# A stack of four graph layers on one core: bias rows copied into the PSUM banks by ScalarE instead of added by a matmul, and the self part of the first two layers accumulated in PSUM

## The edit

- The bias rows are loaded in f32, each spread over all 128 partitions (`bias_rows`, eleven DMAs), instead of being split in two and held in rows 0 and 1. ScalarE copies the row, times 64, into the PSUM bank ahead of each biased product (`bias`), and all matmuls of that product then accumulate (`first=False`). The matmul of ones and bias is gone.
- In stage a the scores move to the columns 384 to 511 of bank a1 (`u_a`). ScalarE writes zeros there after each use, and the three products accumulate onto them. The transposed attention goes to bank a0.
- ScalarE writes the self part, scaled by the attention's diagonal without the division by the row sum, into bank a1; the product with attention accumulates onto it. `self_part`, `ctx_a`, `r_den_a` and `diag_a` are gone. The norm reads bank a1, undivided, with an epsilon of 1e-12 times the square of the row sum.
- At the start TensorE writes into banks a1 and c1 once. The orders, first periods, places of the weight splits and counts of the matmuls without use are others.

```diff
-                ops = [(ones2[:, :], bias_hl[:, m, :])]
+                ops = []
                 for c in (0, 1):
                     ops += [(th[:, c, :], w_hi[:, m, c, :]), (th[:, c, :], w_lo[:, m, c, :])]
-                product(bank[:, 0:D], ops, last=False)
+                product(bank[:, 0:D], ops, first=False, last=False)
...
-                        pe.wait_ge(*self_ready.at(g - 1, 2))
+                        pe.wait_ge(*attn_ta_ready.at(g - 1, 2))
                     turned(a0, lambda c: node_a[:, c * 128:(c + 1) * 128]).then_inc(ta_done[g], 1)
                     yield
                     pe.wait_ge(*hta_hi_ready.at(g, k))
+                    if l or g:
+                        pe.wait_ge(*u_zeroed.at(g, k - 1))
...
                     if l == 0 and g:
-                        pe.wait_ge(*ctx_a_ready.at(g - 1, 2))
-                    product(a1[:, 0:128], [(hta_hi[:, c, :], hta_hi[:, c, :]) for c in range(CHUNKS)], last=False)
+                        pe.wait_ge(*scaled_a_ready.at(g - 1, 2))
+                    product(u_a, [(hta_hi[:, c, :], hta_hi[:, c, :]) for c in range(CHUNKS)], first=False, last=False)
...
                     pe.wait_ge(*attn_a_ready.at(g, k))
-                    pe.wait_ge(*hr_ready.at(g, k))
-                    nc.tensor.transpose(a1[:, 0:128], attn_a[:, :], ident[:, :]).then_inc(ata_done[g], 1)
+                    pe.wait_ge(*self_ready.at(g, k))
+                    nc.tensor.transpose(a0[:, 0:128], attn_a[:, :], ident[:, :]).then_inc(ata_done[g], 1)
                     yield
                     pe.wait_ge(*attn_ta_ready.at(g, k))
-                    product(a1[:, 0:D], [(attn_ta[:, 1 - i, :], sides[:, i, :]) for i in range(2)]).then_inc(ctx_a_done[g], 1)
+                    product(a1[:, 0:D], [(attn_ta[:, 1 - i, :], sides[:, i, :]) for i in range(2)], first=False).then_inc(ctx_a_done[g], 1)
...
                     act.wait_ge(*hs_done.at(g, k))
-                    act.wait_ge(*diag_ready.at(g, k))
-                    nc.scalar.activation(self_part[:, :], a0[:, 0:D], ACT.Copy, scale=diag_a[:, :]).then_inc(self_ready[g], 1)
+                    act.wait_ge(*d_sum_ready.at(g, k))
+                    act.wait_ge(*hr_ready.at(g, k))
+                    nc.scalar.activation(a1[:, 0:D], a0[:, 0:D], ACT.Copy, scale=d_sum[:, :]).then_inc(self_ready[g], 1)
...
+            def bias(bank, n, g, done):
+                if g == 0:
+                    i = 0 if n < 3 else 1 if n < 6 else 2
+                    act.wait_ge(bias_loaded[i], 16 * (3, 3, len(BIASED) - 6)[i])
+                    act.wait_ge(banks_opened, 1)
+                copy(bank[:, 0:D], bias_rows[:, n, :], scale=W_SCALE).then_inc(done[g], 1)
+
+            def biases_a(g):
+                for l in range(2):
+                    k = l + 1
+                    act.wait_ge(*hta_lo_ready.at(g, k))
+                    bias(a0, 3 * l, g, bias_a_set)
+                    yield
+                    act.wait_ge(*neg_max_ready.at(g, k))
+                    bias(a1, 3 * l + 1, g, bias_a_set)
+                    yield
+                    act.wait_ge(*expo_a_ready.at(g, k))
...
+                    copy(u_a, zeros[:, :]).then_inc(u_zeroed[g], 1)
+                    yield
+                    act.wait_ge(*hl_ready.at(g, k))
+                    bias(a0, 3 * l + 2, g, bias_a_set)
+                    yield
...
                     dve.wait_ge(*den_a_ready.at(g, k))
-                    V.reciprocal(r_den_a[:, :], den_a[:, :]).then_inc(r_den_a_ready[g], 1)
-                    yield
-                    dve.wait_ge(*d_sum_ready.at(g, k))
-                    dve.wait_ge(*r_den_a_ready.at(g, k))
-                    V.scalar_tensor_tensor(diag_a[:, :], d_sum[:, :], INV_W, r_den_a[:, :], op0=ALU.mult, op1=ALU.mult)\
-                        .then_inc(diag_ready[g], 1)
+                    V.scalar_tensor_tensor(den_eps[:, :], den_a[:, :], 1e-12, den_a[:, :], op0=ALU.mult, op1=ALU.mult)\
+                        .then_inc(den_eps_ready[g], 1)
                     yield
                     dve.wait_ge(*ctx_a_done.at(g, k))
-                    dve.wait_ge(*self_ready.at(g, k))
-                    V.scalar_tensor_tensor(ctx_a[:, :], a1[:, 0:D], r_den_a[:, :], self_part[:, :], op0=ALU.mult, op1=ALU.add)\
-                        .then_inc(ctx_a_ready[g], 1)
-                    yield
-                    dve.wait_ge(*ctx_a_ready.at(g, k))
-                    yield from moments("a", g, k, ctx_a[:, :])
-                    add_eps("a", g, k, 1e-12)
+                    yield from moments("a", g, k, a1[:, 0:D])
+                    dve.wait_ge(*mean_ready["a"].at(g, k))
+                    dve.wait_ge(*den_eps_ready.at(g, k))
+                    V.tensor_tensor(var_eps["a"][:, :], mean_var["a"][:, 1:2], den_eps[:, :], ALU.add)\
+                        .then_inc(var_eps_ready["a"][g], 1)
                     yield
...
-                    V.scalar_tensor_tensor(scaled_a[:, :], ctx_a[:, :], mean_var["a"][:, 0:1], norms[:, 2 * l, :],
+                    V.scalar_tensor_tensor(scaled_a[:, :], a1[:, 0:D], mean_var["a"][:, 0:1], norms[:, 2 * l, :],
                                            op0=ALU.subtract, op1=ALU.mult).then_inc(scaled_a_ready[g], 1)
```

More of the change, by code:

```diff
@@ L15 @@
 W_STAGES = 4
+BIASED = (0, 1, 2, 3, 4, 5, 8, 11, 12, 15, 16)
 ORDER = {
[L19 to L23, removed]
+    "pe": "yyacbwwwwcwwxccaxxcaccccxxxcxayybxxawbwcbyyyyyyyywdbcwwwxxcxxacxxcxccacccbxcxyybyyybay",
+    "act": "cqeaeebcwecwcwcppppngbpbagfmmmbeximbeciaiencwinccjejbjwccwpccpppbbgjfcbxncbac",
+    "dve": "cccaccbccaaczzaappppzapabaapbapabbipbbpaxbcbbibbibjcaamcccccbcacjcjaqppppbbaapbbapacbbaxba"
+           "ncbnbabbab",
+    "pool": "mcbabanbqa",
 }
 FIRST = {
[4 rows of a table removed]
[4 rows of a table added]
 }
 SPLITS = {
[L33 to L36, removed]
+    "act": [(0, 42), (0, 46), (0, 72), (1, 24), (1, 54), (1, 57), (1, 72), (1, 72),
+            (1, 75), (2, 2), (2, 8), (2, 9), (2, 9), (2, 13), (2, 19), (2, 19), (2, 24), (2, 33), (2, 50)],
+    "dve": [(0, 90), (0, 93), (1, 31), (1, 52), (1, 62), (1, 67), (1, 82), (1, 90),
+            (1, 95), (1, 98), (2, 9), (2, 10), (2, 10), (2, 14), (2, 34), (2, 54), (2, 54), (2, 60), (2, 60)],
 }
@@ L71, in gnn_stack_kernel @@
         w_lo = sb("w_lo", [128, N_W, CHUNKS, D], f16)
-        bias_hl = sb("bias_hl", [128, N_W + 1, D], f16)
+        bias_rows = sb("bias_rows", [128, len(BIASED), D])
         ones2 = sb("ones2", [128, 128], f16)
@@ L94, in gnn_stack_kernel @@
         attn_ta = sb("attn_ta", [128, 2, 128])
+        zeros = sb("zeros", [128, 128])
         sides = sb("sides", [128, 2, D])
[L96 to L99, removed]
+        scaled_a, affine_a = (sb(n, [128, D]) for n in ("scaled_a", "affine_a"))
+        row_max, neg_max, z_sum, edge_sum, d_sum, den_a, den_eps = (
+            sb(n, [128, 1]) for n in ("row_max", "neg_max", "z_sum", "edge_sum", "d_sum", "den_a", "den_eps"))
         node_b = ring("node_b", 2, [128, D])
@@ L139, in gnn_stack_kernel @@
             for n in ("shift", "total", "neg_mean", "squares"))
-        spent = {of: sb(f"spent_{of}", [128, D]) for of in ("in", "ab", "bc", "c")}
+        spent = {of: sb(f"spent_{of}", [128, D]) for of in ("in", "ab", "bc")}
+        spent["c"] = node_c[1]
         psum = lambda name: ctx.enter_context(nc.psum_tensor(name, [128, 512], f32))
@@ L147, in gnn_stack_kernel @@
         c0, c1, c2, c3 = c_banks
+        u_a = a1[:, D:D + 128]
         def chunked(ap):
@@ L174, in gnn_stack_kernel @@
         hta_hi_ready, hta_lo_ready = Signal("hta_hi_ready", 2), Signal("hta_lo_ready", 2)
+        bias_a_set, bias_b_set, bias_c_set = Signal("bias_a_set", 6), Signal("bias_b_set", 2), Signal("bias_c_set", 3)
         ua_done, row_max_ready, neg_max_ready = Signal("ua_done", 2), Signal("row_max_ready", 2), Signal("neg_max_ready", 2)
@@ L177, in gnn_stack_kernel @@
         den_a_ready = Signal("den_a_ready", 2)
-        r_den_a_ready, diag_ready = Signal("r_den_a_ready", 2), Signal("diag_ready", 2)
+        den_eps_ready, u_zeroed = Signal("den_eps_ready", 2), Signal("u_zeroed", 2)
         hl_done, hr_done, hs_done = Signal("hl_done", 2), Signal("hr_done", 2), Signal("hs_done", 2)
@@ L223, in gnn_stack_kernel @@
         w_hi_split, w_lo_split = sem("w_hi_split"), sem("w_lo_split")
-        b_loaded, b_hi_split, b_lo_split, b_spread = sem("b_loaded"), sem("b_hi_split"), sem("b_lo_split"), sem("b_spread")
-        bias_zeroed = sem("bias_zeroed")
+        bias_loaded = [sem(f"bias_loaded{i}") for i in range(3)]
         norms0_loaded, norms_loaded, beta_loaded = sem("norms0_loaded"), sem("norms_loaded"), sem("beta_loaded")
-        qk_bias_loaded = sem("qk_bias_loaded")
+        qk_bias_loaded, banks_opened = sem("qk_bias_loaded"), sem("banks_opened")
         consts_set, consts_ready, dve_consts = sem("consts_set"), sem("consts_ready"), sem("dve_consts")
@@ L233, in quad @@
             return (layer - 4) * QUADS + j + 1
```

(83 more changed lines are left out.)

19 lines of the change are left out of this document (4 added, 15 removed), and 21 rows, old and new, of tables (FIRST, WARM_FIRST, WARM_LAST).

## What the kernel has to compute

```python
h = jnp.maximum(_layernorm(x, axis=-1), 0.0)
# stage a, two layers of:
u = jnp.einsum('bid,bjd->bij', h, h) / temper
a = jax.nn.softmax(u, axis=-1)
delta = a * adjacency_matrix
attn = delta / (jnp.sum(delta, axis=-1, keepdims=True) + 1e-10)
hl = h @ wl.T + b_l
hs = h @ ws.T + b_s
hr = h @ wr.T + b_r
diag_a = jnp.diagonal(attn, axis1=1, axis2=2)
ctx = jnp.einsum('bij,bjd->bid', attn * upper, hl) + diag_a[..., None] * hs + jnp.einsum('bij,bjd->bid', attn * lower, hr)
mean = ctx.mean(-1, keepdims=True)
var = ctx.var(-1, keepdims=True)
o = (ctx - mean) / jnp.sqrt(var + LN_EPS) * g + beta       # LN_EPS = 1e-12
h = jax.nn.relu(o)
# stage b, two layers, with   h_lin = h @ W_lin.T + b_lin
# stage c: v = x @ Wv.T + bv and out @ Wo.T + bo; then v = x @ Wv + bv
```

## Baseline

| | before |
|---|---|
| time, median of 3 runs | 3049.47 us (3048.05 to 3049.65) |
| the profiled execution: its own time | 3049.77 us |
| its span | 3048.0 us |
| instructions | 89342 |
| PE (TensorE matmul) busy | 3023.4 us, 99% of the span, 35765 matmuls |
| PEld (TensorE weight load) busy | 2384.0 us, 78% |
| DVE (VectorE) busy | 2634.0 us, 86% |
| ACT (ScalarE) busy | 2070.9 us, 68% |
| POOL (GpSimd) busy | 410.9 us, 13% |
| chain of waits, followed from the last instruction | PE 95%, issue 1%, DVE 1% |

### Profiler output for the unedited kernel

The page is one execution under the profiler, slowest core; times in us unless marked ns, Lnnn a source line. Parts: engine busy times, 40 slices in busy tenths (PEclk is TensorE's granted clock), DMA queues, the critical chain, the costliest instruction groups (busy, mean ns, idle before and its releaser), DMA issues.

```text
span 3048.0 us, 89342 instructions
## 1 busy us (share of the span) xinstructions
PE 3023.4 (99%) x35765; PEld 2384.0 (78%) x35765; DVE 2634.0 (86%) x7641; ACT 2070.9 (68%) x6037; POOL 410.9 (13%) x652
## 2 busy tenths in 40 slices
PE   8999999999999999999999999999999999999998
PEld 6777777777777777777777777777777777777777
DVE  6888888888888888888888888888888888888885
ACT  5676676766766666766766767667667667667665
POOL 1111111111111111111111111111111111111110
PEclk9999999999999999999999999999999999999999
DMA  5000000000000000000000000000000000000000
GB/s 180 11 11 10 14 11 11 12 14 11 11 14 10 12 14 10 11 13 11 12 10 14 11 11 11 14 11 11 14 10 11 14 11 11 12 13 11 11 7 7
DMA packets 37911, 47.94 MB, mean 16 GB/s; under 512 B 4542, under 2 KB 37498, under 8 KB 37498
## 3 DMA queue, kind: packets, MB, share of 16 engines
q1 hardware_dynamic: 37468, 42.19, 4.3%
q10 hardware_dynamic: 30, 0.03, 0.0%
HBM read 29.59 MB, written 12.58 MB: 14 GB/s over the span
## 4 chain that ended last, share of the span: by engine, by line
PE 95%; issue 1%; DVE 1%; ACT 0%; POOL 0%; POOLq 0%; ACTq 0%
PE bank_a L323 28%; PE bank_c L323 23%; PE bank_b L323 19%; PE bank_c L367 8%; PE bank_b L354 4%; PE bank_c L500 4%; PE bank_b L361 2%; PE bank_c L515 1%; PE bank_b L367 1%; PE bank_a L367 1%; PE bank_c L516 1%; PE bank_c L517 1%; PE bank_b L451 1%; PE bank_a L399 1%; PE bank_b L431 0%
## 5 line engine op out<-in xcount | busy, mean ns | idle before, releaser
L692 ACT ACTIVATE prob<-score,neg_head_max 128x128 f32<-128x128 f32 x1536 | 494.8, 390 | 13.3 <-DVE neg_head_max L943 8.4
L323 PE MATMUL bank_c<-htc_hi,w_lo 128*128 128x128 f16 x2304 | 405.4, 219 | 0.0
L323 PE MATMUL bank_c<-htc_lo,w_hi 128*128 128x128 f16 x2304 | 405.4, 219 | 0.0
L323 PE MATMUL bank_c<-htc_hi,w_hi 128*128 128x128 f16 x2304 | 405.4, 219 | 0.0
L323 PE MATMUL bank_a<-w_hi,hta_hi 128*128 128x384 f16 x1152 | 377.3, 328 | 0.0
L323 PE MATMUL bank_a<-w_lo,hta_hi 128*128 128x384 f16 x1152 | 375.9, 327 | 0.0
L938 DVE SCALAR_TENSOR_TENSOR score<-bank_c,bias 128x384 f32<-128x384 f32 x512 | 282.0, 551 | 66.8 <-PE bank_c L500 66.7
L741 DVE SCALAR_TENSOR_TENSOR pt_lo<-bank_c,pt_hi 128x384 f16<-128x384 f32 x512 | 274.0, 549 | 34.6 <-ACT pt_hi L572 27.4
L1032 POOL TENSOR_TENSOR rstd_a<-var_eps_a,minus_half 128x1 f32<-128x1 f32 x128 | 109.1, 853 | 1359.0 <-DVE var_eps_a L755 1359.0
L943 DVE TENSOR_REDUCE neg_head_max<-score 128x3 f32<-128x384 f32 x512 | 281.9, 551 | 6.9
L572 ACT ACTIVATE pt_hi<-bank_c 128x384 f16<-128x384 f32 x512 | 231.1, 477 | 60.6 <-PE bank_c L367 60.6
(11 more groups left out here) (204 smaller groups left out, 9421.7 us busy)
## 6 DMA issues: line engine op xcount, KB each, us to landing
x_in<-x SPq DMA_DIRECT2D x64, 192.0 KB, 2.4
out<-y_out SPq DMA_DIRECT2D x64, 192.0 KB, 1.8
w_stage<-w_t SPq DMA_DIRECT2D x10, 576.0 KB, 5.0
adj_in<-adj SPq DMA_DIRECT2D x64, 64.0 KB, 2.1
score<-w_t SPq DMA_DIRECT2D x5, 576.0 KB, 5.8
prob<-w_t SPq DMA_DIRECT2D x4, 576.0 KB, 6.6
norms<-norm_rows SPq DMA_DIRECT2D x8, 192.0 KB, 6.2
qk_bias<-biases SPq DMA_DIRECT2D x6, 0.5 KB, 3.6
```

What stands on the lines that cost most here:

```text
L323: mm = nc.tensor.matmul(out_ap, a, b, start=first and i == 0, stop=last and i == len(pairs_of) - 1)
L692: ex = nc.scalar.activation(prob[:, j, c, :], score[:, j, c, :], ACT.Exp, bias=neg_head_max[:, j, c:c + 1])
```

## Measured

New time over old: 0.9774, so faster.

The kernel after takes 2980.72 us (median of 4 runs, 2977.61 to 2981.56), against 3049.02 us for the kernel before in the same session (median of 4, 3048.05 to 3049.65). The ratio is 0.9774, with a 95% interval of 0.9757 to 0.9791: 68 us less. The profiled execution took 2981.56 us, its span is 2979.8 us.

A forecast was written before the change was run, and what follows sets the result against it. The prediction took TensorE to bound the kernel, busy for all of a steady 47.40 us window. It summed 3049.5 - 113 (matmuls) + 4 (waits) + 5 (bias rows) to about 2945 us, range 2932 to 2978 us.

The forecast's parts named there:

- new waits: Biased products on TensorE, each waiting for a ScalarE copy behind an eviction: allowed 0.07 us a graph, 4 us in all.
- The matmuls taken away: TensorE's stream in each graph: eleven 384-column matmuls gone at 0.16 us each, 1.76 us a graph, 113 us in all.
- window of 47.4 us: Steady stretch of the kernel before: TensorE busy for all 47.40 us, VectorE for 41.77 us, ScalarE for 32.42 us.
- The sums of busy time: Per graph, ScalarE rises to about 38.5 us and VectorE falls to about 40.3 us, both below TensorE's 45.6 us.
- the hand-over of the bank: Eviction, copy, then product: strongest way to a slower kernel, over 1.8 us of waits per graph, near 3060 us; slower 0.03.
- 5 us for the bias rows: Start of the kernel: eleven spread rows, 2.2 MB, take 8 us more of the DMA engines, of which 5 us count.
- counting 5 of 8 us: Start of the kernel: 5 us of the rows' 8 us counted, because TensorE's idle time there hid some bias matmuls.

## Review

### Why the direction was right and the range was missed

The prediction was 2945 us, with a range of 2932 to 2978 us; the kernel takes 2980.7 us, just above it and 68 us below the kernel before. The main cause of the gain was named rightly, and its price too: eleven matmuls less in each graph, 1.79 us. What the prediction had wrong is how much of this TensorE keeps: it allowed 0.07 us per graph for new waits, and there are 0.50 us. The start and the end of the kernel cost more than it had counted as well.

**The matmuls taken away (right).** The prediction put the eleven bias matmuls of a graph at 0.16 us each by the starts in the timeline and not at their drawn 0.33 us, 113 us in all. They cost 0.1625 us each, 114 us. That they are the whole gain is shown from both sides: left out of the kernel before, with nothing else changed, they bring it from 3048.5 to 2978.6 us; put back into the kernel after, in the place of the copies, they bring it to 3080.6 us, while the same kernel with neither matmuls nor copies takes 2969.7 us. The Trainium skill, "TensorE: Matmul & The Clock Gate", section "Back-to-back issue gap", gives N/2.4 + 2.5 ns as the isolated gap of a matmul with N columns at full clock; for 384 columns this is 162.5 ns, and the trace agrees with its 0.1625 us. The Trainium skill says in the same section that in a sustained stream this formula gives too much at large N, with about 131 ns for 512 columns; this trace does not agree, as its stream keeps 162.5 ns at 384 columns. A slip without effect on the sum: the prediction took its window of 47.4 us for the time of a graph, which is 46.29 us by the distance of the outputs.

**The new waits of TensorE (the step that failed).** The prediction said that whatever leaves TensorE's stream comes off the time as long as ScalarE and VectorE stay below it in busy time, and allowed 0.07 us per graph for new waits. Measured, in the starts of TensorE's matmuls, are 0.50 us per graph, the balance of what was added and what the new order took away. Over 60 graphs that is 26 us more than allowed, less 2 us that the matmuls gave beyond 0.16 us each, of the 36 us between 2945 and 2980.7 us. The sums of busy time themselves came near: the prediction had ScalarE at 38.5 us per graph and VectorE at 40.3 us, and from 200 to 2800 us they were busy for 36.5 and 39.8 us per graph, both below TensorE. But they do not answer the question. Each engine works in a fixed order, and TensorE waits wherever its own work ends before the step of another engine that it needs. With the eleven matmuls left out of the kernel before and nothing else changed, TensorE lost 0.67 us of the 1.79 us per graph to waits, for an eviction by ScalarE and for a division by VectorE (of the attention of stage b by its row sum): in that order the matmuls had also covered these steps. The kernel after has other waits, and three of its four larger ones it has whether the matmuls are there or not: with the matmuls put back in place of the copies, its graph took 46.62 us, 0.34 us more than in the kernel before, and the stops ahead of the scores of stage c, of the transposes of node_b and of the V product of stage c (its values), none of which waits for a copy, stood at 0.29, 0.32 and 0.26 us. They come with the new order, or with the self part written into PSUM, which no run takes out by itself.

**What the waits hang on (the reason given was mostly the wrong one).** The prediction put its allowance on the hand-over of the bank, eviction, then copy, then product. Only one of the four places where TensorE stops longer than before is of this kind, 0.158 us ahead of the first product of stage a. That alone is over twice the allowance, and the sum had nothing for the others. And it is not the hand-over as such that costs there: the copy could have begun 1.26 us before it did, and stood behind other work in ScalarE's order. With all copies and the waits for them left out, ScalarE had 251 us less to do and the kernel was 11 us faster; the other stops, 0.29, 0.32 and 0.2 us, stayed. That the order makes such a stop is shown for one of them: with node_b, a norm's result for which TensorE waits, put one step ahead on VectorE, nothing else changed, its 0.32 us went to 0.19 us, the graph from 45.00 to 44.88 us and the kernel to 2974.8 us. For the stops ahead of the V product and the scores no such edit was tried. There, the timeline shows ScalarE idle when the bank reached it and TensorE with 0.5 us of work to cover an eviction of 0.49 us. That this is too little for the eviction and the two hand-overs, and so the reason, is argued and not shown.

**The start and the end (the rows near their size, the rest of the two ends missed).** The prediction took 5 us for the bias rows that the DMA engines must bring in. With the rows not loaded the kernel took 2976.9 us, 3.9 us less by the medians; the first output came 5.6 us earlier in the profiled executions, whose granted clocks in the start differ (0.93 and 0.97 over the first 100 us). So the size is about right. The reason given for counting 5 of 8 us, bias matmuls hidden in idle time of the start, would make the gain of the matmuls smaller and not the rows cheaper; that it came out near is luck. The sum also took the full price of the matmuls for all 64 graphs, the filling and the draining of the pipeline included, so that with the rows it counted some 2 us less for both ends together. But TensorE is not always busy there (for 86.7 of the first 100 us in the kernel before), and with the matmuls alone left out of the kernel before, the two ends gave 4.0 us where four graphs at full price would give 7.2 us. In the kernel after the first output came 4.8 us later, and from the 61st to the end it took 3.9 us more. This is the rest of the miss, some 11 us. The 3.9 us at the end stay without the copies (128.7 us there too) and without the loads, and do not appear when the matmuls alone are taken out of the kernel before (123.3 us against 124.8); so they belong to the new order, with its other counts of matmuls without use, or to the self part, and between those it stays open.

**The rest of the change.** The self part accumulated in PSUM and the norm that reads the bank took 55 us from VectorE's busy time. No gain from it shows in the time: with the bias matmuls back in, the kernel after is 1.0% slower than the kernel before, by an interval of 0.9% to 1.2%. What the self part would do in the old order was not tried.

**Accumulating onto what ScalarE wrote.** The Trainium skill, "PSUM — Partial Sum Buffer", section "The four PSUM rules", says that writes of ScalarE and VectorE neither set nor clear the bits which tell a matmul without the opening flag whether to add or to overwrite: it adds to what they wrote where an earlier matmul has left the bit set, and overwrites it where an earlier opening matmul has left the bit clear. The kernel after is laid out for this: it opens banks a1 and c1 once with matmuls, and never opens a bank between a copy and its product. No run here takes these openings away, so no run shows what would happen without them.

### What to carry to other kernels

When work is taken off an engine that is busy for 99%, price it by the distance of its starts, and then ask, for each hand-over, whether the work left between giving a bank away and wanting it back still covers the other engine's step: busy sums of the other engines do not show this. A cheap test ahead of a large rewrite is to leave the work out with no replacement. Here it gave 2978.6 us, where the sum had said 2945 us, and so showed that 0.67 of the 1.79 us per graph would come back as waits. That it came within about 2 us of the finished change is luck, as the waits of that change are others. An order made for the lighter stream is worth a search of its own: one exchange of two steps on VectorE took another 0.13 us off each graph. Measure the result by the period of a repeated instruction, because a busy share hides stops shorter than the overlap of two matmuls.

### What was not expected of the hardware

TensorE's busy time in the profile overstates its use. In the steady stretch of the kernel after it shows 0.55% of idle time (14.5 of 2600 us), while the starts show that the stream without the bias matmuls takes 0.50 us longer per graph of 45.0 us than before, 1.1%. In the window of 2 us that holds a stop of 0.158 us it shows none.
